# Three moved weight loads in a macaron FFN-attention-FFN layer on eight cores

**Trace summary.** One profiled execution on the slowest core, in us unless ns is written; L12 is line 12 of the kernel. 1 busy time (PEld: TensorE's weight loads), 2 busy tenths in 40 slices (PEclk: granted clock), 3 DMA queues, 4 the chain that ended last, 5 costly groups with the idle time before them and its releaser, 6 DMA issues.

```text
span 2498.5 us, 48437 instructions; the slowest of 8 cores (2443.9 to 2498.5 us)
## 1 busy us (share of the span) xinstructions
PE 2324.6 (93%) x13683; PEld 1185.2 (47%) x13948; DVE 1237.6 (50%) x2051; ACT 961.4 (38%) x1865; POOL 266.0 (11%) x267
## 2 busy tenths in 40 slices
PE   5999999999999699999999999799589999999998
PEld 2444666666664233333333333235356666664443
DVE  5665333333344356656665566446133333334764
ACT  3221222222222277777777777551122222222211
POOL 1211000000001111111111111000000000001520
PEclk9999999999999899999999999999799999999999
DMA  9896844444498634534534445528943333377862
GB/s 197 172 192 99 185 69 69 69 69 69 69 212 188 115 81 93 120 93 112 109 83 134 107 97 102 89 56 153 100 77 69 69 69 69 69 214 209 212 134 85
DMA packets 150038, 285.79 MB, mean 114 GB/s; under 512 B 100528, under 2 KB 100528, under 8 KB 133040
## 3 DMA queue, kind: packets, MB, share of 16 engines
q0 software_dynamic: 26768, 164.12, 37.3%
q1 hardware_dynamic: 123040, 118.56, 18.8%
HBM read 331.40 MB, written 61.87 MB: 157 GB/s over the span
## 4 chain that ended last, share of the span: by engine, by line
PE 79%; DVE 7%; DMA 5%; issue 5%; SPq 2%; POOL 1%; ACT 1%; DVEq 0%; ACTq 0%; POOLq 0%
PE sc L607 27%; PE pm L564 17%; PE pm L572 14%; PE pm L607 6%; PE pav L696 4%; PE sc L680 4%; DMA ac<-ac 2%; PE pms L721 2%; PE pms L736 2%; DMA eg<-ac 2%; PE pm L561 1%; DVE ac L970 1%; DMA ac<-x 1%; SPq L1581 1%; DVE tt L1084 1%
## 5 line engine op out<-in xcount | busy, mean ns | idle before, releaser
L970 DVE SCALAR_TENSOR_TENSOR ac<-sc,ac 128x512 f32<-128x512 f32 x780 | 536.5, 691 | 722.1 <-PE sc L607 719.1
L607 PE MATMUL sc<-wt,hh 128*128 (+1 forms) x3244 | 854.8, 381 | 24.7 <-issue 14.2
L1249 ACT ACTIVATE ac<-sc,sml 128x1024 bf16<-128x1024 f32 x512 | 565.8, 1109 | 206.7 <-PE sc L682 206.6
L564 PE MATMUL pm<-tt,wt 128*128 128x256 bf16 x4096 | 526.6, 273 | 33.4 <-issue 22.5
L572 PE MATMUL pm<-tt,wt 128*128 128x512 bf16 x1961 | 519.3, 383 | 15.4 <-DVE hh L976 6.4
L564 PEld LDWEIGHTS pm<-tt,wt 128*128 x4096 | 399.0, 98 | 188.8 <-issue 50.1
L1274 ACT ACTIVATE hh<-pm,eg 128x256 bf16<-128x256 f32 x512 | 214.5, 470 | 678.9 <-PE pm L564 674.9
L607 PEld LDWEIGHTS sc<-wt,hh 128*128 128x128 bf16 x3392 | 330.2, 98 | 303.0 <-issue 34.4
L572 PEld LDWEIGHTS pm<-tt,wt 128*128 128x128 bf16 x2048 | 185.9, 98 | 258.8 <-issue 67.1
L1280 ACT ACTIVATE hh<-pm,b1t 128x512 bf16<-128x512 f32 x152 | 104.4, 687 | 455.3 <-PE pm L572 455.3
L607 PE MATMUL pm<-wt,hh 128*128 128x512 bf16 x824 | 212.8, 380 | 8.7 <-DVE ac L970 6.1
(11 more groups left out here) (118 smaller groups left out, 1136.8 us busy)
## 6 DMA issues: line engine op xcount, KB each, us to landing
wt<-w POOLq DMA_DIRECT2D x127, 1024.0 KB, 12.2
ys<-ac SPq DMA_DIRECT2D x34, 512.0 KB, 5.7
xs<-ac SPq DMA_DIRECT2D x24, 512.0 KB, 5.0
tt<-xs SPq DMA_DIRECT2D x24, 512.0 KB, 5.0
ac<-x SPq DMA_DIRECT2D x16, 512.0 KB, 9.1
xs<-tt SPq DMA_DIRECT2D x16, 512.0 KB, 2.7
ac<-xs SPq DMA_DIRECT2D x16, 512.0 KB, 5.7
lnx<-ac SPq DMA_DIRECT2D x24, 256.0 KB, 2.5
```

The costliest lines, as they stand in the source:

```text
L564: ins = t.matmul(out[:, 256 * q:256 * q + 256], lhs, strip(i, kc)[:, 256 * q:256 * q + 256], start=(kc == 0 and q == 0), stop=(kc == 7 and ...
L607: ins = t.matmul(out, h_ap(kk, hc, tb * 128, 128), rhs, start=(hc == 0), stop=(hc == 3))
L970: v.scalar_tensor_tensor(out=dst, in0=ps, scalar=0.5, in1=dst, op0=ALU.mult, op1=ALU.add).then_inc(s_ev, 1)
L1249: s_.activation(p_ap(g), (sc0, sc1)[g % 2][:, :], AF.Exp, bias=sml[:, 22 + b % 2:23 + b % 2], scale=SCALE, accum_out=zst[:, z:z + 1]).then ...
```

**Timings so far.**

- time, 3 runs: 2503.04, 2519.01, 2517.21 us
- the profiled execution: 2500.12 us, its span 2498.5 us
- spans of cores 0 to 7: 2452.5, 2445.6, 2459.8, 2443.9, 2498.5, 2446.1, 2447.7, 2451.3 us
- TensorE busy, slowest core: 2324.6 us (93%)
- VectorE, ScalarE, GpSimd busy: 1237.6, 961.4, 266.0 us
- chain that ended last: PE 79%, DVE 7%, DMA 5%, issue 5%

**Task.**

```python
x = x + 0.5 * ffn(layernorm(x))
x = x + attn(layernorm(x))
x = x + 0.5 * ffn(layernorm(x))

def ffn(x):                       # D = 1024, hidden = 4096
    top1 = argmax(softmax(x @ gate_w.T))           # one of two experts per token
    routed = relu((x masked to its expert) @ w1[e] + b1[e]) @ w2[e] + b2[e]
    shared = relu(x @ sw1 + sb1) @ sw2 + sb2
    return routed + shared

def attn(x):                      # 16 "heads" of 64; q = k = v
    q = (x @ wq.T + bq).reshape(16, 2, 2048, 64)   # (a sequence's 128 rows make one batch of heads)
    out = softmax(q @ q.T / 32) @ q
    return out.reshape(...) @ wu.T + bu
```

**Change tried.** It moves three groups of weight loads in GpSimd's program; the work of no engine changes.

```diff
                 if q in (0, 1) and u == 6:
                     g.wait_ge(s_mm2, m2(FIRST[part] - 1))
+                    g.wait_ge(s_t[3], strip_fill(part, 3))
                     gp_routed(g, part, 1, 1 + q)
...
         def gp_early(g, k):
...
-            if k == FIRST[S1B] + 2:
+            if k == FIRST[S1B] + 4:
                 for q in range(2, 4):
                     gp_wa(g, q)
...
-                if hs == 20 and b == 14:
+                if hs == 4 and b == 15:
                     g.wait_ge(s_mf, MISC[("q", 15, 1)] + 1)
                     gp_routed(g, R2, 0, 1)
```

**Predicted.** TensorE was taken to bound the kernel (93% busy). Core 4, the slowest, was to lose 47 us: 2498.5 - 47 = about 2451 us; likeliest 2450 us, between 2427 and 2490, with 0.82 for faster by over 1%.

**Outcome.** New time over old: 0.9663, so faster.

| | before | after |
|---|---|---|
| median time | 2513.24 us (4 runs) | 2427.86 us |
| ratio | 1 | 0.9663, 95% interval 0.9619 to 0.9706 |
| profiled execution, its span | 2500.12, 2498.5 us | 2426.58, 2425.0 us |
| spans of cores 0 to 7 | 2452.5, 2445.6, 2459.8, 2443.9, 2498.5, 2446.1, 2447.7, 2451.3 us | 2423.6, 2421.9, 2421.6, 2425.0, 2418.6, 2423.9, 2423.9, 2421.0 us |
| TensorE busy, slowest core | 93% | 96% |

The account below looks back on a forecast made before the run.

Parts of the forecast that it names:

- the three places: Core 4 at 804, 1590.25 and 1739.70 us: TensorE stands where the projection's, R2's first and slice 1's pieces meet transposes.
- the waits of 15.1, 15.8 and 37.8 us: TensorE's waits on core 4: first block's layer norm transpose, block 15's scores, and strips at R2's beginning.
- 12 + 14 + 21 = 47 us: Savings claimed on core 4: 12 us at the layer norm transpose, 14 at block 15's scores, 21 at R2's beginning.
- the 3 us set aside: First layer norm transpose: one ordinary piece still leaves ahead, so only 12 of the 15.1 us were claimed.
- The other cores were to end near 2430 us: Cores other than 4, at 2444 to 2460 us before, were to lose 15 to 25 us.
- the fifth strip's transpose still meets slice 1's pieces and can come late: R2's beginning, core 4: the reason for claiming only 21 of the 37.8 us.
- the slowest core is still one that the collision hits: After the change, the R2 collision was still to hit the slowest core; core 4 was forecast at about 2451 us.
- The unexplained 20.0 us: R2's beginning, core 4: the part of TensorE's 37.8 us standing given no cause, beside 10.8 and 7.0 us.
- The strongest miss that was named: Slice 1's pieces late or starving the fifth strip, projection's pieces meeting block 1's transpose: R2 stall stays, about 2505 us.

**Why the prediction was right, and where its sizes fell short.**

**The main cause.** DMA transposes that share the DMA engines with weight loads came late, and TensorE stood for them; the change takes loads and transposes apart at three places. About half of the gain is at the beginning of the second routed stage (R2), where four loads of 1 MB met the fourth strip, a transpose of 512 tokens sorted by expert: with only that wait added to the kernel before, the time fell from 2486 to 2508 us to 2455 to 2459 us (ratio 0.984; the whole change 0.966). In the first routed stage (R1) the wait changes nothing: its loads leave 15.1 to 15.4 us behind the strip on every core with or without it. The other half is the two loads moved within attention: undone one at a time, the output projection's gave 2442 to 2452 us (ratio 0.980) and R2's first pieces 2442 to 2443 us, against 2428 us.

**Right: the three places and the mechanism.** The prediction named the three loads, the transposes that they met, and the waits of 15.1, 15.8 and 37.8 us on the slowest core. Each came back when its part was undone: 13.2 to 15.5 us on all cores, 5.7 to 17.5 us on all cores, and a stall of 55 us on one core (11 us on two more). With the strip and the four loads (slice 1's pieces) leaving 0.7 us apart, all eight cores stood and the time was 2474.5 us; with the strip as late and the loads behind its landing it was 2428.7 us (one run each).

**Luck: the number.** The prediction's likeliest time was 2450 us, between 2427 and 2490. The measured 2427.86 us is 0.9 us inside the lower end, and one of the three runs, 2426.58 us, lies below it. The direction and the places were understood; that the time still fell in the range owes more to its width than to the sum.

**Too small: what was subtracted.** The prediction took 12 + 14 + 21 = 47 us off the slowest core; that core's span fell by 79.9 us. The terms fell short in two ways. First, each wait went away nearly whole, 68.7 us together. One ordinary weight piece still leaves 3.7 us ahead of the first layer norm transpose, but the wait that this leaves was at most 1.4 us on any core that the profile's lists show, not the 3 us set aside. Second, the half clock had no term: behind each of the five waits TensorE ran at a granted 0.50 (the level of 1.2 GHz) for 2.7 to 5.8 us before it was back at 1.00, 11.8 us by the sum over those stretches. The other cores were to end near 2430 us and ended at 2421 to 2425 us.

**Failed: "the fifth strip's transpose still meets slice 1's pieces and can come late".** This was the reason to take only 21 of the 37.8 us at R2. The short fifth strip does meet the four loads: on the core that was slowest it takes 33.8 us from issue to landing after the change, 48.7 us before. But it now leaves at 1710 us, directly behind the fourth strip, where before it was stuck in SyncE's queue until 1773 us. It lands before TensorE needs it, or up to 2.6 us late. The prediction priced the fifth strip by its own duration and not by the queue ahead of it. With that, its step that the slowest core is still one that the collision hits failed as well: the cores lie within 6.4 us of each other.

**The unexplained 20.0 us.** Of the 37.8 us at R2, the profile names no cause for 20.0 ("issue"). They belong to the same meeting: no run in which the pieces wait for the strip has them. It looks like TensorE's own instructions arriving late. These are the DMA queues of core 4 before, over 1745 to 1778 us and over 1778 to 1780.6 us (packets, MB, time as a share of 16 engines); TensorE stood from 1760.6 to 1780.56 us:

```profile
q1 hardware_dynamic: 1355, 0.35, 82.1%
q0 software_dynamic: 127, 0.94, 43.4%
```

```profile
q0 software_dynamic: 19, 0.15, 103.2%
q1 hardware_dynamic: 33, 0.02, 63.5%
q8 instruction: 1, 0.02, 2.3%
```

The instruction queue moved nothing for 33 us, where the page has 150 packets in 2498.5 us; one packet came, and TensorE went on. A gap alone proves nothing, since gaps of 25 to 30 us stand elsewhere in this profile without such a stall. But all seven "issue" stalls of this kind at R2, 1.9 to 21.9 us long, two in this profile, two with the wait taken away and three with strip and pieces leaving together, ended the same way: TensorE went on 2.2 to 2.5 us after an instruction packet began. Which engine's instructions these are the trace does not say, so this stays an inference. The Trainium skill (Runtime: NRT & Kernel Launch, "Instruction fetch mechanics") says that each sequencer fetches its instructions in blocks of 16 KiB through a DMA queue of its own, and that the cost is mostly hidden. The size agrees (2.46 MB in 150 packets); if the inference is right, the hiding did not hold here.

**The strongest miss that was named** (slice 1's pieces late, a new wait in attention's block 1, 2505 us) did not come. Slice 1's pieces left at 1709 to 1716 us, and no wait for weights is on any core's list. The projection's pieces left 8.9 us behind block 1's layer norm transpose on core 4; a gather of GpSimd came later there (GpSimd idle for 23.5 us on core 3, 8.1 before), and TensorE did not wait.

**What to carry to other kernels.**

In this kernel a transfer that one engine issued was delayed by what another engine issued at the same moment, and the program order of neither showed it: list, for each long wait on a DMA, every load that left within the few us around the late transfer's issue. Where a short transfer that the busiest engine needs soon can meet a bulk load that nobody needs yet, let the load wait for the short transfer's landing; here that left at most 3.5 us of waiting for a strip on any core of the profiles with it, and with the whole change the cores ended within 6.4 us of each other. Where a distance in time already keeps two transfers apart on most cores, look at all cores and several runs: the time is that of the core where the distance was too short, and before the change that was one core in some runs and up to five in others. And add to each removed wait the half clock behind it, here 1.4 to 2.9 us for each.

**What the runs showed of the hardware.**

In these traces a transpose beside a bulk load fell into two very different paces. After the change, the fifth strip (from on-chip memory) runs beside slice 1's pieces; the queues of core 4 from 1725 to 1735 us:

```profile
q0 software_dynamic: 212, 1.53, 97.2%
q1 hardware_dynamic: 214, 0.05, 6.4%
```

The two queues move equally many packets, and a packet of the transpose takes 0.064 x 160 us / 214 = 0.05 us. The Trainium skill (DMA: Bandwidth & Descriptors, "Queues, rings and completion order") says that each DMA engine goes round its queues at the granularity of packets. These counts agree, as far as counts can show it. Before, over the 33 us of core 4 shown above, the fourth strip's packets (from DRAM) took 0.821 x 528 us / 1355 = 0.32 us each on average, and both queues together moved 39 GB/s while the engines read as busy. An alternation of packets does not explain that pace. Nor does the strip's source in DRAM by itself. With strip and pieces leaving 0.7 us apart, the same strip met the same loads on every core, and both paces are there; from 1714 to 1730 us on cores 7 and 5:

```profile
q0 software_dynamic: 402, 2.92, 94.8%
q1 hardware_dynamic: 403, 0.10, 7.8%
```

```profile
q1 hardware_dynamic: 457, 0.12, 150.4%
q0 software_dynamic: 28, 0.20, 6.1%
```

The strip moves about as many packets in both. What differs is the load: 402 packets against 28, and the strip then held SyncE's queue for 27.0 us on core 7 and 47.1 us on core 5. What decides which pace a core falls into stays open.
